# A two-layer edge-conditioned GNN: 49 node tiles in place of 50, node stages written out, and the one-off index work reordered

### Which function is being tuned?

```python
h = jnp.maximum(_layernorm(x, axis=-1), 0.0)                  # x: 6250 x 96
def _egnn_conv(x, src, dst, edge_attr, W_msg, W_edge, W_root, b):
    msg = x[src] @ W_msg + edge_attr @ W_edge                 # 200000 edges, edge_attr 32 wide
    agg = jax.ops.segment_max(msg, dst, num_segments=x.shape[0])
    agg = jnp.where(jnp.isneginf(agg), 0.0, agg)
    return agg + x @ W_root + b
c1 = jax.nn.leaky_relu(_egnn_conv(h, src, dst, edge_attr, W1_msg, W1_edge, W1_root, b1))
c2 = jax.nn.leaky_relu(_egnn_conv(c1, src, dst, edge_attr, W2_msg, W2_edge, W2_root, b2))
return x + c2
```

### What does the change do?

The node rows are padded to 49 tiles of 128 (6272) in place of 50 (6400); each hot step has 49 matmuls and its one-hot 6272 columns, each of which takes up exactly 7 rows of `search_space`. The node stages are written out over chunk lists (nine of 5 and one of 4; then twice nine of 5 and two of 2). `tile_no` no longer shares its buffer with the dst rows, so ScalarE writes it right after the first node stage. VectorE counts rows 0 to 6 between the splits of the first node stage, and builds the one-hots of chunk 0 as their part of the space comes free; the counts of rows 28 to 39 on ScalarE move behind the first round of the edge loop, as does `measure_runs` on VectorE. The transpose of `through_cut` moves from before the edge loop to its end. In the second node stage TensorE takes the root products of a chunk behind the transposes of the next, and no longer in pairs of chunks.

```diff
@@ -27,9 +27,38 @@
 N_NODES, N_EDGES, D, DE = 6250, 200000, 96, 32
 
 NODE_CHUNK = 5
-NODE_CHUNKS = 10
-NODE_TILES = NODE_CHUNK * NODE_CHUNKS
+NODE_TILES = 49
 NODE_ROWS = P * NODE_TILES
+NODE_SIZES = ((5,) * 9 + (4,), (5,) * 9 + (2, 2), (5,) * 9 + (2, 2))
+NORM_TILES = (0, 25, NODE_TILES)
+
+
+def list_node_chunks():
+
+    stages, n = [], 0
+    for sizes in NODE_SIZES:
+        assert sum(sizes) == NODE_TILES
+        firsts = [sum(sizes[:c]) for c in range(len(sizes))]
+        stages.append([(n + c, (n + c) % 2, first, size) for c, (first, size) in enumerate(zip(firsts, sizes))])
+        n += len(sizes)
+    return stages
+
+
+NODE_STAGES = list_node_chunks()
+NODES_DONE = [stage[-1][0] + 1 for stage in NODE_STAGES]
+FIRST_UPDATE = NODES_DONE[0]
+
+
+def in_half(n, half):
+
+    return (n + 1 - half) // 2
+
+
+def agg_landed(n):
+
+    return sum(size for stage in NODE_STAGES[1:] for m, half, _, size in stage if half == n % 2 and m <= n)
+
+
 
 GROUP = 4
 CHUNK_GROUPS = 7
@@ -48,10 +77,11 @@
 ROW_BATCHES = ((0, 5, False), (5, 18, True), (18, 26, True), (26, 34, True), (34, 40, False))
 EARLY_COLS = 40
 LATE_BATCHES = ((40, 47), (47, 49), (49, SEARCH_COLS))
+ROWS_UNDER = 28
 SCALAR_FOUND = slice(5, 34)
-FIND_BEFORE = (13, 4, 1, 3)
+FIND_BEFORE = (13, 4, 1, 2, 2)
 FIND_EACH = 1
-VECTOR_COUNTED = 15
+VECTOR_COUNTED = 14
 HOT = {0: 3, 2: 3, 4: 3, 6: 3}
 HOTS = len(HOT)
 EDGE_BANKS = (0, 1, 2, 3, 4, 0, 1, 2, 3, 4, 0, 1, 2, 3)
...
@@ -64,7 +94,9 @@
 
 
 META = 2 * CHUNK + 1
-EARLY_SIGNS = SCALAR_FOUND.stop - SCALAR_FOUND.start + EARLY_COLS - VECTOR_COUNTED
+UNDER_SIGNS = SCALAR_FOUND.stop - SCALAR_FOUND.start + ROWS_UNDER - VECTOR_COUNTED
+EARLY_SIGNS = UNDER_SIGNS + EARLY_COLS - ROWS_UNDER
+assert HOTS * NODE_TILES * P // 2 <= ROWS_UNDER * SEARCH
 LATE_SIGNS = EARLY_SIGNS + SEARCH_COLS - EARLY_COLS
 assert SEARCH * SEARCH == EDGE_ROWS
 
...
@@ -111,7 +143,7 @@
         wide = search_space[:, 0:HOTS * NODE_TILES * P // 2].bitcast(bf16).rearrange(
             "p (q k e) -> p q k e", k=NODE_TILES, e=P)
         tile_no = sb("tile_no", [P, NODE_TILES, P], bf16)
-        dst_sb = tile_no[:, :, :].rearrange("p k e -> p (k e)")[:, 0:2 * STEPS].bitcast(i32)
+        dst_sb = sb("dst_sb", [P, STEPS], i32)[:, :]
         warm = sb("warm", [P, 1])
         tile_row_i = sb("tile_row_i", [P, NODE_TILES], i32)
         tile_row = sb("tile_row", [P, NODE_TILES], bf16)
...
@@ -573,77 +595,82 @@
                     act.wait_ge(centred, part + 1)
                     nc.scalar.activation(squares[:, x_part(part)], root_sb[:, x_part(part)],
                                          ACT.Square).then_inc(squared, 1)
-            for part in range(2):
+            def take_root(part):
+
                 act.wait_ge(var_ready, part + 1)
                 nc.scalar.activation(std[:, x_part(part, 1)], var[:, x_part(part, 1)],
                                      ACT.Sqrt).then_inc(std_ready, 1)
-                if part == 0:
-                    find_rows(found, found + FIND_BEFORE[3])
-                    found += FIND_BEFORE[3]
+
+            take_root(0)
+            find_rows(found, found + FIND_BEFORE[3])
+            found += FIND_BEFORE[3]
 
...
-                def copy_round(i, m):
-                    for half in range(2):
-                        copy_hT(half, 2 * m + half)
-                    for half in range(2):
-                        copy_y(half, 2 * m + half)
-                        copy_hi(half, 2 * m + half, i)
-                    for half in range(2):
-                        copy_root(half, 2 * m + half, i)
-
+                    nc.scalar.copy(root_sb[:, node_cols(first, size)],
+                                   node_ps(half, 1)[:, 0:size * D]).then_inc(root_stored, 1)
+
+                last = len(chunks) - 1
                 if stage == 0:
 
-                    for half in range(2):
-                        copy_hT(half, half)
-                    more = found
-                    for n in range(NODE_CHUNKS - 2):
-                        copy_y(n % 2, n)
-                        copy_hi(n % 2, n, n // 2)
-                        copy_hT(n % 2, n + 2)
-                        copy_root(n % 2, n, n // 2)
+                    copy_hT(0)
+                    copy_hT(1)
+                    more = found + FIND_BEFORE[4]
+                    find_rows(found, more)
+                    take_root(1)
+                    for c in range(last - 1):
+                        copy_y(c)
+                        copy_hT(c + 2)
+                        copy_root(c)
                         find_rows(more, min(more + 2, SCALAR_FOUND.stop))
                         more = min(more + 2, SCALAR_FOUND.stop)
-                    for n in range(NODE_CHUNKS - 2, NODE_CHUNKS):
-                        copy_y(n % 2, n)
-                        copy_hi(n % 2, n, n // 2)
-                    for n in range(NODE_CHUNKS - 2, NODE_CHUNKS):
-                        copy_root(n % 2, n, n // 2)
+                    copy_y(last - 1)
+                    copy_y(last)
+                    copy_root(last - 1)
+                    copy_root(last)
                 else:
-                    node_rounds(act, stage, copy_round)
+                    for c in range(last):
+                        copy_hT(c)
+                        if c:
+                            copy_root(c - 1)
+                        copy_y(c)
+                    copy_root(last - 1)
+                    copy_hT(last)
+                    copy_y(last)
+                    copy_root(last)
 
             def hot_copies(layer):
                 for half in range(2):
-                    act.wait_ge(y_stored[half], 16 * (NODE_CHUNKS // 2) * (layer + 1))
+                    act.wait_ge(y_stored[half], 16 * in_half(NODES_DONE[layer], half))
 
                 def hot_round(i, m):
...
-                rounds(act, layer, hot_round, (lambda: find_rows(EARLY_COLS, SEARCH_COLS)) if layer == 0 else None)
+                rounds(act, layer, hot_round, count_other_rows if layer == 0 else None)
+
+            def count_other_rows():
+
+                search_rows(ROWS_UNDER, EARLY_COLS)
+                find_rows(EARLY_COLS, SEARCH_COLS)
 
             node_copies(0)
             act.wait_ge(hot_in[0], 16)
             act.wait_ge(mids_ready, 4)
             place_hot(0)
+            nc.scalar.copy(tile_no[:, :, :], tile_row[:, :].unsqueeze(2).to_broadcast((P, NODE_TILES, P))
+                           ).then_inc(tile_no_ready, 1)
+            search_rows(VECTOR_COUNTED, ROWS_UNDER)
+            hot_copies(0)
             act.wait_ge(throughT_ready, 1)
             nc.scalar.copy(through_cutT[:, :], lastT_ps).then_inc(throughT_copied, 1)
-            nc.scalar.copy(tile_no[:, :, :], tile_row[:, :].unsqueeze(2).to_broadcast((P, NODE_TILES, P))
-                           ).then_inc(tile_no_ready, 1)
-            search_rows(VECTOR_COUNTED, EARLY_COLS)
-            hot_copies(0)
             search_late_rows()
             node_copies(1)
             hot_copies(1)
@@ -694,6 +726,8 @@
...
@@ -745,20 +781,19 @@
                 link(nc.vector.scalar_tensor_tensor(patch_row_f[:, :], first_len[:, :], -1.0, run_base[:, :],
                                                     ALU.add, ALU.add))
                 nc.vector.tensor_copy(patch_row[:, :], patch_row_f[:, :]).then_inc(patch_row_ready, 1)
-                link(nc.vector.memset(carryT[:, 0:1], 0.0))
-                link(nc.vector.memset(zero_state[:, :], 0.0))
-
-            def split_y(half, n, c):
-
-                its_tiles = bass.ds(c * NODE_CHUNK, NODE_CHUNK)
+
+            def split_y(n, half, first, size):
+
+                cols = slice(0, size * D)
+                its_tiles = slice(first, first + size)
                 dve.wait_ge(y_hi_ready, n + 1)
-                nc.vector.tensor_tensor(tiles(rest[:, half, :]), tiles(y_sb[:, half, :]),
+                nc.vector.tensor_tensor(tiles(rest[:, half, cols]), tiles(y_sb[:, half, cols]),
                                         y_parts[:, its_tiles, 0, :], ALU.subtract).then_inc(rest_ready, 1)
                 dve.wait_ge(rest_ready, n + 1)
-                nc.vector.tensor_copy(y_parts[:, its_tiles, 1, :], tiles(rest[:, half, :])
+                nc.vector.tensor_copy(y_parts[:, its_tiles, 1, :], tiles(rest[:, half, cols])
                                       ).then_inc(y_mid_ready, 1)
                 dve.wait_ge(y_mid_ready, n + 1)
-                nc.vector.tensor_tensor(y_parts[:, its_tiles, 2, :], tiles(rest[:, half, :]),
+                nc.vector.tensor_tensor(y_parts[:, its_tiles, 2, :], tiles(rest[:, half, cols]),
                                         y_parts[:, its_tiles, 1, :], ALU.subtract).then_inc(y_parts_ready, 1)
 
...
@@ -775,9 +810,9 @@
                     hot_ids(half).bitcast(bf16)[:, q * P:(q + 1) * P].unsqueeze(1).to_broadcast((P, NODE_TILES, P)),
                     tile_no[:, :, :], ALU.is_equal).then_inc(onehot_ready, 1)
 
-            def count_in_first_rows():
-
```

(175 more changed lines are left out.)

115 lines of the change are left out of this document (39 added, 76 removed).

### Where does the old version spend its time?

The page is one execution under the profiler, slowest core; times in us unless marked ns, Lnnn a source line. Parts: engine busy times, 40 slices in busy tenths (PEclk is TensorE's granted clock), DMA queues, the critical chain, the costliest instruction groups (busy, mean ns, idle before and its releaser), DMA issues. The chain is left out here.

```text
span 3631.9 us, 70232 instructions
## 1 busy us (share of the span) xinstructions
PE 3383.1 (93%) x25369; PEld 2672.7 (74%) x25369; DVE 3122.1 (86%) x5366; ACT 362.3 (10%) x801; POOL 2712.0 (75%) x2869
## 2 busy tenths in 40 slices
PE   4999999999999999999599999999999999999980
PEld 3777777777777777777477777777777777777760
DVE  7899999988888888889669888888888888888882
ACT  7100000000000000000120000000000000000000
POOL 7677777777777777777767777777777777777775
PEclk8999999999999999999679999999999999999995
DMA  6334343333333333333323333333333333333333
GB/s 197 84 110 120 110 116 115 110 109 110 110 109 110 109 110 109 110 109 110 110 82 109 110 109 110 109 110 109 110 109 110 109 110 109 110 109 110 109 110 104
DMA packets 181235, 402.71 MB, mean 111 GB/s; under 512 B 70407, under 2 KB 75847, under 8 KB 180951
## 3 DMA queue, kind: packets, MB, share of 16 engines
q0 software_dynamic: 92608, 149.11, 19.5%
q1 hardware_dynamic: 88598, 253.26, 19.1%
HBM read 240.54 MB, written 161.61 MB: 111 GB/s over the span
## 5 line engine op out<-in xcount | busy, mean ns | idle before, releaser
L454 POOL DMA_INDIRECT ring<-y_table,meta_sb x2688 | 2547.4, 948 | 840.1 <-issue 816.8
L1052 PE MATMUL psum<-y_parts,search_space 128*128 128x288 bf16 x22400 | 2820.0, 286 | 24.2 <-DVE search_space L773 24.2
L1052 PEld LDWEIGHTS psum<-y_parts,search_space 128*128 128x128 bf16 x22400 | 2199.2, 98 | 556.0 <-DVE search_space L773 24.4
L773 DVE TENSOR_TENSOR search_space<-psum,tile_no 128x6400 bf16<-128x6400 bf16 x448 | 1560.4, 3484 | 0.1
L869 DVE SCALAR_TENSOR_TENSOR ring<-ring,cut 128x96 f32<-128x96 f32 x3135 | 991.8, 316 | 61.7
L844 DVE TENSOR_TENSOR ring<-ring,psum 128x288 f32<-128x288 f32 (+1 forms) x784 | 387.5, 494 | 268.0 <-DMA ring<-y_table,meta_sb 212.2
L1039 PE MATMUL psum<-w_edge_sb,ea 128*128 128x288 f32 (+1 forms) x1568 | 524.1, 447 | 39.7 <-DVE ring L844 37.1
L660 ACT COPY y_and_h<-psum 128x288 f32<-128x288 f32 x448 | 178.8, 399 | 3067.9 <-PE psum L1052 3062.1
L1039 PEld LDWEIGHTS psum<-w_edge_sb,ea 128*128 128x128 f32 x1568 | 263.2, 190 | 164.9 <-DVE ring L844 78.5
L851 DVE TENSOR_REDUCE ring<-y_and_h 128x96 f32<-128x288 f32 x448 | 214.0, 478 | 38.0 <-ACT y_and_h L660 38.0
L1048 PEld LDWEIGHTS psum<-w_edge_sb,ea 128*128 128x128 f32 x896 | 170.8, 191 | 47.4
(11 more groups left out here) (87 smaller groups left out, 304.5 us busy)
## 6 DMA issues: line engine op xcount, KB each, us to landing
maxima<-ring SPq DMA_DIRECT2D x112, 960.0 KB
ea<-ea_t SPq DMA_DIRECT2D x114, 448.0 KB, 4.0
ring<-y_table,meta_sb POOLq DMA_INDIRECT x2688
maxima<-ring SPq DMA_DIRECT2D x112, 384.0 KB
hot_sb<-hot_src SPq DMA_DIRECT2D x114, 256.0 KB
y_table<-y_and_h SPq DMA_DIRECT2D x20, 240.0 KB, 2.4
meta_sb<-meta SPq DMA_DIRECT2D x114, 28.5 KB, 3.5
ring<-x_rows SPq DMA_DIRECT2D x2, 1200.0 KB, 8.9
```

The source lines that it names most:

```text
L454: pool.indirect_dma_start(out=ring_step(slot, j), out_offset=None, in_=y_table[:, :], in_offset=bass.IndirectOffsetOnAxis(ap=meta_sb[:, ha ...
L773: nc.vector.tensor_tensor(wide[:, q, :, :], hot_ids(half).bitcast(bf16)[:, q * P:(q + 1) * P].unsqueeze(1).to_broadcast((P, NODE_TILES, P) ...
L1052: last = nc.tensor.matmul(hot_bank(half, q), wide[:, q, k, :], y_parts[:, k, :, :].rearrange("p s d -> p (s d)"), start=False, stop=k == N ...
```

### What were the times without the change?

| what | value |
|---|---|
| median of three executions | 3632.96 us |
| the profiled execution: its time, its span | 3633.69 us, 3631.9 us |
| TensorE matmul busy | 3383.1 us (93%) |
| VectorE busy | 3122.1 us (86%) |
| GpSimd busy, without the issue between its instructions | 2712.0 us (75%) |
| ScalarE busy | 362.3 us (10%) |
| first edge gather issued, layers 1 and 2 | 72.37 us, 1859.70 us |
| last edge gather issued, layers 1 and 2 | 1763.30 us, 3541.55 us |

### What was predicted before the run?

GpSimd's row gathers, 1.25 us each and 30 us per chunk, were taken to pace both edge loops; savings where GpSimd stands still, 8.6 + 1.7 + 2.0 = 12.3 us, took 3632.96 to 3621 us, range 3612 to 3630.

### Faster or slower?

Run time stayed within half a per cent, down by 0.43%.

The changed kernel takes 3620.64 us (median of 8 executions, 3614.07 to 3629.85), the kernel before 3635.22 us beside it (8 executions, 3629.14 to 3646.97): ratio 0.9957, 95% interval 0.9941 to 0.9973. That is 14.6 us less.

The account below looks back on a forecast made before the run.

Parts of the forecast that it names:

- Tiles off the path: Edge loops: the 50th tile's 56 us of TensorE and 31 us of VectorE count as off the path; 24 gathers per chunk stay.
- The wait before chunk 2: GpSimd's 8.95 us wait for VectorE to leave the ring goes, as chunk 0's one-hots are built earlier: 8.6 us net.
- The slower case: After round 0, ScalarE's delayed counts (15 us) stall one-hots and ring, on top of a later first gather: about 3652 us, chance 0.04.
- The turn between the layers: 12.46 us from last aggregate to first edge gather: small chunks mostly give back; one gather and one late row less, 1.7 us.
- The end: Kernel end: one gather less (1.25 us), three VectorE steps on two tiles instead of five (1 us), less a buffer wait: 2 us.

### Why was the prediction right, and where its steps were off?

The prediction was 3621 us with a range of 3612 to 3630; measured were 3620.64 us, 14.6 us below the kernel before. The forecast was made of three terms: 8.6 us for a wait of GpSimd ahead of chunk 2, 1.7 us at the turn between the layers, 2.0 us at the end. Two executions of the changed kernel were traced, one of 3629.85 us (the first trace) and one of 3614.41 us (the second trace).

**The main cause of the gain** is that GpSimd, whose gathers pace both edge loops, starts the gathers of chunk 2 8.5 to 11.5 us sooner (at 132.49 and 129.47 us in the two traces, against 141.00). Two moves bring this about: VectorE builds the one-hots of chunk 0 as soon as their space is free, and ScalarE takes its second square root behind the first copies of hT (the transposed node rows that TensorE multiplies) and not ahead of them; this is called the square root's move below. With both undone chunk 2 started at 140.81 us, as before, and the kernel took 3627.2 against 3615.22 us on the same chip. That is 12.0 us of the 23.3 us that the change gave there.

**Tiles off the path: right for the loops.** The prediction said that GpSimd's gathers, 24 of 1.25 us in each chunk, pace the loops, so that the 56 us of matmuls and 31 us of one-hots saved by the 49th tile bring nothing there. With the matmuls and one-hots cut to 39 tiles, which leaves out the rows of the other ten, the kernel took 3618.05 us though TensorE was 362 us less busy. With 50 tiles and the rest of the change it took 3622.3 us, against 3618.05 and 3613.71 us for two variants with 49 tiles on that chip. So the tile gives 4 to 9 us, and between the traces these lie at the turn and at the end.

**The wait before chunk 2: right in place and size, incomplete in its cause.** GpSimd waited 8.95 us for VectorE, and the prediction gave the whole of the gain there to the one-hots built sooner. For executions like that of the first trace this is what the runs show: with the one-hots and counts put back, and the first gather at the same place (72.84 against 72.36 us), a wait of 7.35 us came back and chunk 2 started at 139.88 us instead of 132.49. But the median of that kernel was 3616.42 us, where 3632 had been expected, as low as with the whole change. What the step missed is ScalarE's second square root, which waits for VectorE's variance. Before, TensorE idled behind it, and did its first products at half the rate (start, duration, wait):

```profile
30.72 2.34 PE L982 MATMUL psum<-ident,ring 128*96 128x128 f32 x10 [3.54 <-ACT hT L593]
32.85 8.69 PE L991 MATMUL psum<-w_node_sb,hT 96*128 96x96 f32 x40
```

In the second trace, the same products:

```profile
28.79 4.60 PE L1018 MATMUL psum<-w_node_sb,hT 96*128 96x96 f32 x40
```

They start at 28.7 to 28.8 us in place of 32.85 and take 4.60 to 5.08 us, so the stage is some 8 us ahead after its first pair of chunks. GpSimd gains by it too: on the way to its first edge gather it waits for a count that ScalarE makes between the copies, 1.93, 3.67 and 5.10 us in the three traces with the square root first (of which 3.67 in the kernel before), and not at all in the seven others, one of them the kernel before with the square root alone moved. The prediction took no earlier first gather into its sum and priced none of this. That 8.6 us met the 8.5 us of the first trace is in part luck: there TensorE's clock fell near 43 us, the last product of the stage ended at 70.9 us (66.8 before), and the lead was lost again, so that only the one-hots were left to gain by. In the second trace the clock stayed up, the stage ended at 57.9 us, and chunk 2 came 11.5 us sooner.

**Why the two moves don't add.** The gathers of chunk 2 can start when the first 48 gathers are out, 60.0 us after the first, and when VectorE is through the first group of chunk 1, as only then their half of the ring buffer is free; the later of the two decides. In the four traces with a wait, the gathers start 31.0 to 31.3 us after the last one-hot of chunk 0 ends: at 141.00 after 109.7 us in the kernel before, and with both moves undone at 140.81 after 109.8 us. In the six without a wait they start 60.0 to 60.2 us after the first gather. With the square root alone back in its place the last one-hot ends at 105.5 us, which would allow 136.5, and the start at 139.80 us is 60.0 us after a late first gather.

How much each move gives by itself is less sure than what both give. Undoing the square root's move alone cost 3.5 us (3618.74 against 3615.22), which two of its four executions don't show at all. Undoing the one-hots' alone gave a ratio to the kernel before of 0.9938, like the 0.9940 of the whole change on another chip. The square root's move alone, in the kernel before, gave 9.0 us (3629.54 against 3638.51 us, interval 4 to 14 us), but its one trace, of an execution of 3634.15 us, has chunk 2 at 143.13 us and doesn't show the gain. The executions of these kernels with the lowest times have no trace; that in them TensorE ran at full rate through the first node stage fits the rest and is not shown.

**The slower case** that the prediction named, the delayed counts of ScalarE holding up the one-hots and the ring for some 15 us, didn't come: from chunk 2 on no edge gather inside a layer waited over 0.4 us in either trace.

**The turn between the layers: right that the small chunks give their gain back, and too small in its sum.** Taken were 1.7 us. From the last edge gather of layer 1 to the first of layer 2 it was 96.4 us. It is 95.9 and 92.9 us in the two traces, and 92.7 to 94.0 us in the five other traces with 49 tiles, so mostly 2.4 to 3.7 us less. With a last chunk of 4 in place of 2 and 2 it was 92.7 us, and the kernel took 3613.71 us, so the small chunks are not the reason for what was gained. With 50 tiles and the rest of the change it was 94.8 us. So 1.6 us come from that rest and the tile gives the other 1 to 2, of which a gather less is 1.25 us.

**The end: too large.** 2.0 us were taken, 1.0 us was measured (90.3 to 89.3 and 89.4 us from the last gather to the end). VectorE's last three steps take 1.1 us in place of 2.0 as forecast, and a gather is gone; longer waits between the small chunks (0.67 and 1.24 us ahead of a gather in the two traces) take part of it back. But this stretch scatters by as much: it was 88.7 us in the kernel before with the square root alone moved, and 88.5 to 89.8 us in the variants with 49 tiles.

**The sum.** 8.6 + 1.7 + 2.0 = 12.3 us met 14.6 us in the first comparison, whose interval reaches from 10 to 21 us, and 23.3 us in the second, from 16 to 28. The forecast lies near the first and is too low for the second. The missing part fits the missed step, the square root: it brings 2.95 us by an earlier first gather in the second trace, and it may bring more against executions in which the kernel before keeps the half rate to the end of its first node stage, of which there is no trace.

**What stays open.** With both moves undone 11.3 us are left between that kernel and the one before. In their traces (3627.05 and 3633.69 us) 6.7 us of span are left: 3.2 at the turn, 0.5 at the end, 2.8 in the loops, whose scatter between traces is of that size, and 0.2 ahead of chunk 2. The rest is that the traced execution of the kernel before is 4.8 us below its median there, and no other was traced. One more part of the change acts at the start: the tile numbers have their own buffer, and ScalarE's wait of 4.22 us ahead of writing them is gone. With both moves undone it writes them at 73.41 us, as before (73.55), though its last product of the stage ended 4.1 us later (70.83 against 66.78), so an estimate from these two traces is up to 4 us. It was not tried by itself.

### What carries over to other kernels?

Find the engine that is never free once its issue time is counted, here GpSimd with 75% busy and 0.30 us of issue after each 0.95, and price a change only by where that engine stands still. Follow such a wait back through every engine to the start of the program: a short instruction that waits for a slow one, in front of copies that others need, held up TensorE by 3.5 us here and GpSimd by 3.7 us. And when two chains meet at one wait, undo the parts together as well as one by one: undone alone, one part cost nothing that the times show and the other 3.5 us within the noise, and undone together they cost 12 us. Last, look at the single executions and not only at the median: two of these variants fall into two groups some 9 us apart, and a single trace shows only one of them.

### What did the runs show of the hardware?

**A rate that the granted clock doesn't show.** With ScalarE's second square root put back ahead of the first copies, TensorE did this in four stretches of 10 us from 30 to 70 us (busy time of PE, PEld, DVE, ACT and POOL, granted clock, DMA share, GB/s):

```profile
30.00:40.00 10.00, 9.79 (x47) 9.73 (x47) 5.86 (x12) 5.57 (x14) 7.73 (x9) 1.00 0.68 183
40.00:50.00 10.00, 10.00 (x48) 9.68 (x48) 5.13 (x10) 6.45 (x16) 6.63 (x7) 1.00 0.77 228
50.00:60.00 10.00, 10.00 (x49) 9.67 (x48) 5.84 (x13) 5.13 (x10) 4.75 (x7) 1.00 0.44 125
60.00:70.00 10.00, 10.00 (x49) 9.69 (x49) 5.39 (x11) 4.60 (x8) 7.59 (x10) 1.00 0.79 225
```

The column of the granted clock says 1.00, and the engine does 47 to 49 matmuls in 10 us nearly without a pause, the same as at a granted 0.50 in a trace of the changed kernel (48 and 49); 40 products take 8.69 us, against 4.60 us where it runs at full rate. In the three traces with the square root first (the kernel before among them) TensorE had idled 3.4 to 3.5 us ahead of it, and the first 40 products take 8.68 to 8.69 us at a recorded 1.00; in the seven others they take 4.60 to 5.32 us. That the idle time brings the slow rate is not shown apart from the square root's place. So the duration of equal matmuls is the thing to read, and the recorded level only beside it. The Trainium skill, "TensorE: Matmul & The Clock Gate", in the section "Seeing it yourself", warns that the trace's clock events have been observed to be unreliable and should not be fully trusted one by one; these rows agree (8.69 us at a recorded 1.00).

**A first node stage with two speeds.** In the changed kernel the clock fell to 0.50 near 43 us in one trace and stayed at 1.00 to 60 us in the other, in the same program on the same work, and the first edge gather moved from 69.42 to 72.36 us. With the square root put first, and the products at half rate to the end of the stage, it was at 79.84 us.

**A gather's record is shorter than the gather.** GpSimd's instruction lasts 0.95 us and the next one follows 0.30 us later, while the list of transfers on the profile's page after gives 2.4 us from issue to landing for the same gathers:

```profile
ring<-y_table,meta_sb POOLq DMA_INDIRECT x2688, 2.4
```

The Trainium skill, "Perfetto Trace Analysis", in the section "DMA Instruction — SWDGE (GPSIMD)", says that such an instruction's end is the end of descriptor generation and not of the data's movement; the trace agrees, with 0.95 us against 2.4 us. In the loops GpSimd never stands over 0.4 us between two gathers, from the start of chunk 2 on, and their distance stayed at 1.25 us with 362 us less of TensorE's work. So it is the issuing of the gathers that paces the loops. That their traffic doesn't is argued from this and was not tried; all transfers of the kernel together move 111 GB/s.
